# A relu issued one step earlier on ScalarE, and one wait split in two on TensorE, in a software-pipelined attention and FFN kernel

### What does this kernel compute?

```python
def _rotary(x, xa, rh_w, rh_b):
    ...
    out_r = xr * fr[:, None] - xi * fi[:, None]
    out_i = xr * fi[:, None] + xi * fr[:, None]
...
q = _rotary(q, x, rh_w, rh_b)
k = _rotary(k, x, rh_w, rh_b)
qn = _ln(q, ln_w, ln_b)          # per head, 8 channels
kn = _ln(k, ln_w, ln_b)
scores = jnp.einsum('bhqd,bhkd->bhqk', qn, kn) / np.sqrt(HD)
attn = jax.nn.softmax(scores, axis=-1)
...
# FFN
r = sigmoid(einsum('btc,dc->btd', xr, W_r))
k = einsum('btc,dc->btd', xk, W_k)
k_act = square(relu(k))
out = r * einsum('btc,dc->btd', k_act, W_v)
```

### What does the change do?

On ACT, `ffn_kr` is cut into `ffn_k` (relu) and `ffn_r` (tanh). The relu moves from step 6, after that step's exponential, to step 5, ahead of `spread`; the tanh stays in step 6. On PE, `centre` waits only for the cosine product ahead of its first matmul (from the third batch on), and for the sine product between its two matmuls.

```diff
         def centre(b):
             wait(pe, "cosed", b)
-            wait(pe, "sined", b)
+            if b < 2:
+                wait(pe, "sined", b)
             wait(pe, "square", b - 1)
             wait(pe, "centred", b - 1)
             wait(pe, "gv", b - 7)
             nc.tensor.matmul(psA[:], centre_w[:, 0, :], YC[:], start=True, stop=False)
+            wait(pe, "sined", b)
             nc.tensor.matmul(psA[:], centre_w[:, 1, :], YS[:], start=False, stop=True).then_inc(S["c_ps"], 1)
...
-        def ffn_kr(b):
+        def ffn_k(b):
             wait(act, "kr_ps", b)
             wait(act, "kact", b - 1)
             nc.scalar.activation(KR[:], psA[:, 0:T], ACT.Relu).then_inc(S["krelu"], 1)
+
+        def ffn_r(b):
             wait(act, "gv", b - 1)
             nc.scalar.activation(TH[:], psA[:, T:2 * T], ACT.Tanh, scale=0.5).then_inc(S["th"], 1)
...
                 if p == 5:
+                    if on(c - 6):
+                        ffn_k(c - 6)
                     if on(c):
                         spread(c)
                 if p == 6:
                     if on(c - 6):
-                        ffn_kr(c - 6)
+                        ffn_r(c - 6)
```

More of the change, by code:

```diff
@@ L779, in closing @@
             yield B + 4, 0
-            ffn_kr(B - 2)
+            ffn_k(B - 2)
+            ffn_r(B - 2)
             on_t(B - 1)
@@ L783, in closing @@
             yield B + 4, 2
-            ffn_kr(B - 1)
+            ffn_k(B - 1)
+            ffn_r(B - 1)
             yield B + 4, 3
```

### What does the profiler show before the change?

The page is one execution under the profiler, slowest core; times in us unless marked ns, Lnnn a source line. Parts: engine busy times, 40 slices in busy tenths (PEclk is TensorE's granted clock), DMA queues, the critical chain, the costliest instruction groups (busy, mean ns, idle before and its releaser), DMA issues.

```text
span 1345.7 us, 32479 instructions
## 1 busy us (share of the span) xinstructions
PE 1286.9 (96%) x10587; PEld 845.7 (63%) x10587; DVE 1092.2 (81%) x2310; ACT 869.7 (65%) x2184; POOL 505.5 (38%) x816
## 2 busy tenths in 40 slices
PE   6989999999999999988999999999999998999996
PEld 5545555555555555544666666666666665888885
DVE  4789999999999999865878787888788875787875
ACT  2268888888888888875565566556655653656563
POOL 4546666666676766532111111111111100333332
PEclk9999999999999999999999999999999999999998
DMA  2322222222233332210100010000000001233331
GB/s 61 100 77 76 80 79 76 80 83 81 85 93 105 105 81 83 72 35 17 36 25 30 28 51 29 29 29 25 29 29 29 17 17 37 83 86 88 87 88 31
DMA packets 102107, 79.67 MB, mean 59 GB/s; under 512 B 13797, under 2 KB 95270, under 8 KB 101942
## 3 DMA queue, kind: packets, MB, share of 16 engines
q1 hardware_dynamic: 100964, 77.05, 20.0%
q10 hardware_dynamic: 978, 0.54, 0.1%
HBM read 49.76 MB, written 27.79 MB: 58 GB/s over the span
## 4 chain that ended last, share of the span: by engine, by line
PE 49%; issue 1%; DVE 1%; ACT 1%; POOL 0%; POOLq 0%; DVEq 0%; ACTq 0%
PE b_psZ L1447 4%; PE b_psD L1368 4%; PE b_psZ L1379 4%; PE b_g L1431 4%; PE d_psH L1978 4%; PE b_g L1418 4%; PE d_psO L1987 4%; PE b_psM L1480 2%; PE b_psR L1424 2%; PE b_psL L1409 2%; PE b_psR L1440 2%; PE b_psD L1470 2%; PE b_psM L1492 1%; PE d_psV L2019 1%; PE b_psM L1500 1%
## 5 line engine op out<-in xcount | busy, mean ns | idle before, releaser
L827 DVE TENSOR_REDUCE a_MX<-a_psS 128x4 f32<-128x1024 f32 x248 | 302.9, 1221 | 38.6 <-PE a_psS L322 37.1
L630 ACT ACTIVATE a_PT<-a_psE 128x1024 f32<-128x1024 f32 x252 | 260.0, 1032 | 85.0 <-PE a_psE L339 84.8
L1844 POOL TENSOR_TENSOR b_SWB<-b_b2col,b_SW 128x128 f32<-128x128 f32 x65 | 38.8, 597 | 356.1 <-ACT b_SW L1563 356.1
L355 PE MATMUL a_psV<-a_PT,a_VX 128*32 128x256 f32 x2048 | 137.1, 385 | 0.0
L1582 ACT ACTIVATE b_TH<-b_psZ 128x512 f32<-128x512 f32 x65 | 38.9, 598 | 128.1 <-PE b_psZ L1379 124.4
L322 PE MATMUL a_psS<-a_KS,a_QS 48*128 48x256 f16 x992 | 97.6, 275 | 9.4 <-DVE a_MX L827 8.5
L339 PE MATMUL a_psE<-a_QS,a_KS 50*128 50x256 bf16 x1008 | 97.4, 271 | 2.6 <-ACT a_PT L630 2.4
L1602 ACT ACTIVATE b_PR<-b_psL,b_mx 128x128 f32<-128x128 f32 x260 | 93.1, 368 | 1.0
L355 PEld LDWEIGHTS a_psV<-a_PT,a_VX 128*32 128x32 f32 x2048 | 53.4, 109 | 50.8 <-issue 28.5
L1730 DVE SCALAR_TENSOR_TENSOR b_HH<-b_TH,b_psZ 128x512 f32<-128x512 f32 x65 | 44.8, 689 | 44.1 <-ACT b_TH L1582 44.0
L1447 PEld LDWEIGHTS b_psZ<-b_HT,b_w_t 128*128 128x128 f32 x520 | 63.0, 191 | 23.7 <-ACT b_HT L1594 23.7
(11 more groups left out here) (305 smaller groups left out, 3349.5 us busy)
## 6 DMA issues: line engine op xcount, KB each, us to landing
a_KS<-kparts SPq DMA_DIRECT2D x63, 192.0 KB
a_QS<-qparts SPq DMA_DIRECT2D x126, 96.0 KB
qparts<-a_QP SPq DMA_DIRECT2D x64, 96.0 KB, 2.2
a_X<-x_in SPq DMA_DIRECT2D x32, 128.0 KB, 2.3
kparts<-a_KP SPq DMA_DIRECT2D x64, 64.0 KB, 2.1
x<-a_X SPq DMA_DIRECT2D x32, 128.0 KB, 1.8
b_X<-x SPq DMA_DIRECT2D x32, 128.0 KB, 2.1
zT<-b_XT SPq DMA_DIRECT2D x32, 128.0 KB, 2.1
```

The source lines that it names most:

```text
L355: mm = nc.tensor.matmul(psV[32 * h:32 * h + 32, 0:T], VX[:, b % UV, kt, at:at + 32], PT[:, gg, kt, h, :], start=(gg == 0 and kt == 0), sto ...
L630: nc.scalar.activation(PT[:, g % 2, :, h:h + 2, :].rearrange("q k s t -> q s k t"), shifted_banks(b, p), ACT.Exp).then_inc(S["exp"], 1)
L827: nc.vector.reduce_max(MX[:, b % 2, :].rearrange("q (s n) -> q s n", s=2)[:, :, 2 * p:2 * p + 2], score_banks(b, p)[:], AX.X).then_inc(S[" ...
```

### How fast was the old version?

| what | value |
|---|---|
| time, median of 3 | 1348.31 us |
| the profiled execution | 1347.45 us, span 1345.7 us |
| PE busy | 1286.9 us, 96% |
| DVE busy | 1092.2 us, 81% |
| ACT busy | 869.7 us, 65% |
| POOL busy | 505.5 us, 38% |
| stretch 318.0 to 370.5 us (three periods of phase a): PE, DVE, ACT, POOL busy | 51.60, 48.80, 43.03, 35.63 us |
| phase a's last period ends at about | 633 us |

### Faster or slower?

The time after is 1334.63 us, the median of 4 runs (1333.63 to 1336.6), against 1348.2 us before (4 runs). Its likeliest case had 8 us.

The account below looks back on a forecast made before the run. PE was taken to bound phase a; closing its waits for the squared relu (0.23 us) and the centring (about 0.07 us) gives 0.30 us a period, over 26 to 28 periods 8 us: 1340.5 us, range 1336.5 to 1345.5.

Parts of the forecast that it names:

- likeliest case: Whole kernel: 8 us less, giving 1340.5 us; chance of faster by over 0.2% put at 0.84.
- PE bounds phase a, so closed gaps on PE are time gained: Phase a, stretch of three periods: PE busy 51.60 of 52.50 us, so what counts is whether its few gaps close.
- The relu fits into ACT's idle time ahead of the spread: ACT after step 5's exponential: the relu's 0.38 us fits into 0.51 us idle; spread still starts at about 313.04.
- The wait for the squared relu costs 0.23 us a period: PE ahead of ffn_v, waiting for POOL's square: 0.23 us in each of 28 periods, which should vanish.
- nothing goes to PE's path in return: Moving the relu earlier on ACT adds nothing to PE's path, so the 0.23 us should vanish.
- The sum of 0.30 us: Phase a, each period: the wait for the square (0.23 us) and the centring's wait (about 0.07 us) together.
- I count 26 to 28 periods: Phase a: the gain counts in 26 to 28 periods, as the last ones drain under other limits, giving 8 us.
- a matter of 0.07 us: PE's load ahead of the centring waits 0.28 us a period against 0.21; splitting the wait removes about 0.07 us.

Follow-up runs that it names:

- the second pair: The kernel before and the changed kernel, each run once more unchanged with its own profile: 1347.43 us (ratio 0.9997) and 1335.04 us (ratio 0.9902).

### Why the range was missed: the direction and the steady part held, the start was left out

The change took 13 us off (ratio 0.9904, 0.9888 to 0.9919), and the forecast was 8 us with at most 12. What follows goes through its steps.

**PE bounds phase a, so closed gaps on PE are time gained: held.** PE was busy for 51.60 of 52.50 us in a steady stretch before and 52.41 after, and the period of phase a fell from 17.59 to 17.24 us. The Trainium skill's page "Perfetto Trace Analysis", section "Optimization Strategy", advises to find the gaps on the most contended engine regime by regime, and to make what it waits for start sooner. The trace agrees: 0.26 us of ACT's work moved to an idle moment ended a wait of PE, and the filling of the pipeline was a regime of its own, with larger gaps.

**The relu fits into ACT's idle time ahead of the spread: held.** The spread kept its place, and ACT's idle time ahead of it fell from 0.51 to 0.25 us. With the tanh put there as well the idle time went to nearly nothing and the period stayed at 17.23 us. With the relu behind the spread the period was still 17.23 us for ten batches, as long as the head scales came in time; from batch 17 on they came late, the relu then delayed the next exponential, PE waited for that, and the period was 17.38 us. So for most of the gain it was enough that the relu went earlier; the idle moment saved 0.14 us a period where the head scales were late.

**The wait for the squared relu costs 0.23 us a period: too small.** I divided the idle time of PE's matmuls by 28 periods. Step by step through the timeline, the distance from step 7's shifted scores to the product with the square was 0.55 and 0.65 us in turn, and is 0.31 us after: 0.29 us less on average. The idle time in the matmul's row (0.17 and 0.27 us in turn) is smaller, because it counts from the end of the matmul before; where nothing holds the product up, it begins 0.07 us before that end. Moving the relu alone took 0.24 us off the period (1341.29 us in all), the split wait alone (PE waits for the sine product only between the centring's two matmuls) 0.04 (1343.96 us), both together 0.35: 0.07 us more than the two by themselves.

The forecast knew no such link and said that nothing goes to PE's path in return. The traces show the link on DVE. One step of its head scales takes 0.23 us where it begins a little ahead of POOL's second addition for the FFN; where it begins while that addition runs, it ends 0.09 us behind it, each time (batches 6 to 30 of the twelve profiles). In the kernel before it took 0.44 and 0.55 us in turn, and that is why the wait for the square took 0.55 and 0.65 us in turn: the spread, the next exponential and the relu all come behind it. With the relu alone the step began some 0.03 us behind the start of POOL's addition and took 0.78 us, which gave 0.05 of the 0.29 us back. With the split wait alone it took 0.61 us instead of 0.55 in every second period, which took up the gain there. With both it began 0.01 to 0.05 us ahead of POOL's addition and took 0.23 us in 20 and 23 of 25 periods; those took 17.22 us, the others 17.33. The sum of 0.30 us should have been 0.35. Over 25 periods that is 8.8 us instead of 7.5, and about 1.3 us of the miss.

**"I count 26 to 28 periods", with 0.30 us in each and nothing outside them: this is the step that failed.** I took the split wait for a matter of 0.07 us in periods like the one I had read, and counted nothing for the first ones. There PE arrives at the centring before the sine product and waits for it: the time from the start of the cosine product to the centring's first weight load took 1.35 us in the fourth batch and takes 0.73 after. With the wait split for batches 2 to 5 alone and every other period as before, the kernel took 1345.36 us, a ratio of 0.9979 (0.9970 to 0.9988): 2.8 us from four batches. At the same clock 0.4, 0.5, 0.6 and 0.06 us of it are seen in the four periods, 1.6 us. The rest goes with the clock, as far as the profiles tell. In both profiles of the kernel before, PE was granted 0.90 or 0.91 of 2.4 GHz on average between 56 and 74 us, which means some 3 us at 1.2 GHz (18 x 0.09 / 0.5), and in the second of them the period in which that fell took 16.8 us; with fillers in the same kernel (three matmuls whose product is overwritten, ahead of PE's longest wait in each of the first two periods of the loop) it was 15.4 us at a clock of 1.00. In both profiles of the changed kernel, and in both of the kernels with the split wait alone, the clock stayed at 1.00 there and the period took 14.9 us.

**The sum as measured.** By the two profiles: 2.1 us in the first six periods, 8.8 us in the next 25, 0.9 us in the last ones, 0.5 us behind phase a. That makes 12.3 us, where the timed runs have 13. The main cause of the gain is the period of phase a: 17.24 us instead of 17.59, since PE no longer waits for the squared relu (0.3 us in all between 100 and 600 us, where it was 6.5). The main cause of the surprise is the start, with 2.1 us by these two profiles and 1.7 by the second pair (batch 6 at 107.1 and 105.4 us); next come the 1.3 us by which the steady periods gave more, and 0.9 us in the last ones.

**What stays open.** Why the clock falls between 56 and 74 us in one kernel and not in another. The Trainium skill's page "TensorE: Matmul & The Clock Gate", section "What's actually happening", says that the clock is set by how busy the engine has been recently. The runs here neither bear it out nor refute it: fillers ahead of PE's longest wait went with a clock of 1.00 in the kernel before, but with 0.91 in the changed kernel, which has 1.00 without them. Of eight profiles of kernels with the split wait four have 1.00 in this stretch, three 0.91 and one 0.81; of three without it and without fillers none has 1.00. Each variant has one or two profiles. So how much of the 2.1 us of the start is owed to the split wait itself, and how much to where the clock happened to fall, is known only as roughly 1.6 us against the rest. The fillers alone, in the kernel before, took off as much as the wait split for four batches (1345.09 us, a ratio of 0.9977), without touching that wait: a start without the low stretch may be worth as much, and the timings alone can't tell the two apart. In a second profile of the kernel before, another low stretch between 560 and 600 us made phase a's end 2.2 us longer, with the same program. No experiment moved POOL's addition away from the DVE step, so the 0.11 us between periods with and without the slow step rest on the timelines alone. Nor was it followed up what made that step slow in single periods of the changed kernel. That phases b and d took 0.5 us less in the first pair of profiles was not explained either; in the second pair they took 701.3 and 701.0 us.

### What carries over to other kernels?

Cost a change in the stages where it acts, and the filling of a pipeline is a stage: where the bounding engine has less to do it arrives early, and a wait that looks like 0.07 us in the steady part can be 0.5 us there. The parts of a change may give more together (0.35 us) than one by one (0.24 and 0.04): here a DVE step that took 0.44 to 0.78 us because it began during an addition of POOL slipped ahead of it only with both. So look for instructions whose duration changes, and not only for waits. When work is moved on a helper engine, look for its idle moments: ahead of the spread the relu was free in every period, and a few instructions later only as long as the head scales came in time; after that it cost 0.14 us a period.

### What did the hardware show that I had not expected?

A wait on a semaphore between the two matmuls of one PSUM accumulation cost almost nothing: the second matmul began 0.96 us behind the first with it (313.58 to 314.54 us) and 0.93 us behind without it. That goes with the centring beginning 0.10 us earlier in the period and the next scores only 0.07 us earlier.

A DVE step of 128x64 float32 that reads `hn` twice and writes to PSUM depended on a few hundredths of a microsecond. Begun while POOL was adding two 128x256 float32 tiles, it ended 0.09 us behind POOL, in every period of batches 6 to 30 in twelve profiles, and took up to 0.82 us. Begun 0.01 to 0.05 us ahead of POOL's addition, it took 0.23 us, and POOL's addition 0.78 us instead of 0.73.

The granted clock in the first 100 us was not a property of the program alone. Both profiles of the changed kernel had one longer low stretch between 30 and 39 us and no other up to 105 us; the kernel with relu and tanh ahead of the spread, which is the same program up to about 100 us, had a shorter one there and one more between 63 and 69 us (0.91 between 56 and 74 us), and still reached batch 6 sooner, at 104.0 us against 105.4 and 105.6.
